# Two issues on one DMA queue change places: the key pack of one attention unit and the row-maxima load of the unit before it

### What is the reference?

```python
for l in range(LAYERS):                      # 6 layers, B = 4 sequences, T = 512
    keys = jnp.concatenate([past, x], axis=1)
    q, k, v = (x @ Wq.T + bq), (keys @ Wk.T + bk), (keys @ Wv.T + bv)   # split in 16 heads of 8
    scores = jnp.einsum('bqhd,bkhd->bhqk', q, k) / jnp.sqrt(HEAD_DIM)
    attn = jax.nn.softmax(jnp.where(valid, scores, neg), axis=-1)
    o = jnp.einsum('bhqk,bkhd->bqhd', attn, v).reshape(B, T, C) @ Wo[l].T + bo[l]
    x = _ln(x + o, ln1_g[l], ln1_b[l])
    ff = jax.nn.gelu(x @ W1[l].T + b1[l], approximate=False) @ W2[l].T + b2[l]
    x = _ln(x + ff, ln2_g[l], ln2_b[l])
...
x = x + _layernorm(_L0_attn_ref(_layernorm(x), ...))   # the layers above
x = x + _layernorm(_L0_ffn_ref(_layernorm(x), ...))    # token mix
x = x + _layernorm(_L1_attn_ref(_layernorm(x), ...))   # causal attention with gates
x = x + _layernorm(_L1_ffn_ref(_layernorm(x), ...))    # 3 of 8 experts per sequence
```

### What was edited?

In SyncE's loop over the slots the two `pack` loops now stand ahead of the `load_max` loop. Nothing else changes: no instruction is added or removed, and no wait.

```diff
             for g in range(TOTAL):
-                for half in range(2):
-                    for u in due(g, MAX0 + 10 + 8 * half, MAX0 + 12 + 10 * half):
-                        load_max(u, half)
                 for u in due(g, QP + 1):
                     pack(u, "q")
                 for u in due(g, KP + 1):
                     pack(u, "k")
+                for half in range(2):
+                    for u in due(g, MAX0 + 10 + 8 * half, MAX0 + 12 + 10 * half):
+                        load_max(u, half)
                 for l in loads_due(g):
                     load(l)
```

### Where does the old version spend its time?

The page is one execution under the profiler, slowest core; times in us unless marked ns, Lnnn a source line. Parts: engine busy times, 40 slices in busy tenths (PEclk is TensorE's granted clock), DMA queues, the critical chain, the costliest instruction groups (busy, mean ns, idle before and its releaser), DMA issues.

```text
span 1322.3 us, 46954 instructions
## 1 busy us (share of the span) xinstructions
PE 1049.7 (79%) x20080; PEld 725.7 (55%) x20080; DVE 801.6 (61%) x2451; ACT 779.2 (59%) x1419; POOL 404.7 (31%) x544
## 2 busy tenths in 40 slices
PE   1466999999999999988999899977667768887935
PEld 0245666666666666666666666655434335444513
DVE  2466667666666777775666766666477765643111
ACT  5144666666666666656666666665545757566531
POOL 4323233332323323322233333334444422202020
PEclk9578999999999999999999999989768979897957
DMA  4211212213211311131221321200201203010110
GB/s 133 48 51 51 50 52 51 52 51 87 51 37 44 85 46 46 41 85 51 51 52 51 87 52 51 52 11 16 36 14 37 42 12 97 11 50 9 49 56 9
DMA packets 72626, 64.79 MB, mean 49 GB/s; under 512 B 16226, under 2 KB 66914, under 8 KB 72418
## 3 DMA queue, kind: packets, MB, share of 16 engines
q1 hardware_dynamic: 72418, 61.78, 18.4%
HBM read 15.70 MB, written 1.05 MB: 13 GB/s over the span
## 4 chain that ended last, share of the span: by engine, by line
PE 46%; DVE 21%; ACT 14%; issue 8%; POOL 7%; SPq 2%; DMA 2%; POOLq 0%; ACTq 0%; DVEq 0%
DVE mx L1008 9%; PE d L647 7%; PE s L530 6%; PE a L511 5%; ACT probs L802 4%; PE d L730 3%; DVE ztok L1119 3%; PE a L637 3%; PE a L430 3%; PE d L430 3%; PE a L719 2%; PE d L557 2%; PE d L545 2%; PE d L464 2%; ACT L880 2%
## 5 line engine op out<-in xcount | busy, mean ns | idle before, releaser
L802 ACT ACTIVATE probs<-a 128x443 f32<-128x443 f32 (+2 forms) x736 | 358.3, 538 | 251.1 <-PE a L511 247.8
L1008 DVE TENSOR_REDUCE mx<-d 128x2 f32<-128x378 f32 (+1 forms) x768 | 346.4, 508 | 102.7 <-PE d L464 102.6
L530 PE MATMUL s<-probs,vals 128*32 128x189 f32 (+5 forms) x3968 | 193.1, 320 | 14.7 <-ACT probs L802 14.4
L530 PEld LDWEIGHTS s<-probs,vals 128*32 128x32 f32 x3968 | 122.9, 112 | 56.9 <-ACT probs L802 20.1
L511 PE MATMUL a<-qpack,kpack 64*64 64x189 bf16 (+4 forms) x3968 | 141.9, 242 | 0.0
L430 PE MATMUL d<-band,identb 64*64 64x252 bf16 x1152 | 89.6, 301 | 60.1 <-DVE mx L1008 44.5
L464 PE MATMUL d<-kpack,qpack 62*64 62x189 bf16 (+1 forms) x3072 | 128.2, 242 | 0.0
L1005 DVE TENSOR_REDUCE mx<-d 128x1 f32<-128x512 f32 (+7 forms) x256 | 98.3, 445 | 28.5 <-PE d L479 28.1
L1334 POOL TENSOR_SCALAR veps<-mv 128x4 f32<-128x4 f32 x48 | 11.0, 228 | 306.1 <-DVE mv L1109 306.0
L430 PE MATMUL a<-band,identb 64*64 64x252 bf16 x1152 | 83.8, 281 | 18.6 <-ACT probs L802 11.4
L637 PE MATMUL a<-xmid,w 128*128 128x512 f32 x192 | 94.4, 618 | 4.1 <-ACT hid L880 4.1
(11 more groups left out here) (180 smaller groups left out, 1926.4 us busy)
## 6 DMA issues: line engine op xcount, KB each, us to landing
kpack<-kparts SPq DMA_DIRECT2D x168, 128.2 KB, 2.9
qpack<-qparts SPq DMA_DIRECT2D x168, 128.0 KB, 3.2
qpack<-mrows SPq DMA_DIRECT2D x224, 4.0 KB
w<-in_w SPq DMA_DIRECT2D x12, 256.0 KB, 3.8
w<-in_wa SPq DMA_DIRECT2D x12, 256.0 KB, 3.1
w<-in_wb SPq DMA_DIRECT2D x12, 256.0 KB, 3.5
rowt<-in_rowt SPq DMA_DIRECT2D x6, 384.0 KB, 3.6
stream<-in_x SPq DMA_DIRECT2D x4, 256.0 KB, 4.9
```

The costliest lines, as they stand in the source:

```text
L530: mm = pe.matmul(s_ps[32 * j:32 * j + 32, q0:q0 + w - skip], vals[:, u % 2, at:at + 32], probs[:, n % SETS, j, col + skip:col + w], start= ...
L802: act.activation(probs[:, n % SETS, j, 0:width], a_ps[A.bank("exp", u, v, b)][:, 0:width], ACT.Exp, scale=SCALE).then_inc(a_emptied, 1)
L1008: red = dve.tensor_reduce(out[:, 2 * tb:2 * tb + 2], bank[:, 0:2 * width].rearrange("p (t k) -> p t k", k=width), AX.X, ALU.max)
```

### How fast was the old version?

| | |
|---|---|
| median of 3 runs | 1324.34 us (1324.06 to 1325.88) |
| the profiled execution's own time | 1324.06 us |
| span of the profiled execution | 1322.3 us |
| TensorE matmul busy | 79% of the span |
| VectorE busy | 61% |
| ScalarE busy | 59% |
| GpSimd busy | 31% |
| mean granted TensorE clock | 0.916 |

### What was expected?

TensorE and VectorE were taken to bound the kernel in turn, never SyncE's queue. A mean stall of 1.05 us less about 0.4 us slack left 0.65 us; 21 x 0.65 = 13.7 us gave 1338 us, range 1329 to 1349 us.

### Faster or slower?

Change in run time: +1.5%.

| | before | after |
|---|---|---|
| median of 4 runs each | 1325.11 us (1324.06 to 1329.06) | 1344.97 us (1343.77 to 1348.72) |
| ratio after to before | | 1.0149, 95% interval 1.0118 to 1.0180 |
| the profiled execution's own time | 1324.06 us | 1351.89 us |
| its span | 1322.3 us | 1350.1 us |

The changed kernel takes 19.9 us more. Its profiled execution was 6.9 us above the median of its timed runs, so its rows are read for where time goes, and the size of the whole is read from the timed runs.

The account below looks back on a forecast made before the run.

Parts of the forecast that it names:

- The mechanism: SyncE's queue: the load, behind the key-part wait and six pack issues, starts at 536.4 instead of 530.0 us; TensorE's scores wait.
- The key pack gains nothing: Key pack in SyncE's queue: still starts at about 532.4 us, since GpSimd writes the last key part until 532.41.
- The lateness of each unit: TensorE's stall before the scores: about 0.6 us, 1.6 us with a 4.75 us pack, 1.05 us as the mean.
- The slack: VectorE takes up the turned sums at 540.9 us, half done near 540.5: about 0.4 us hidden, 0.65 us stay.
- the forecast's 21 units: Some 21 units in full step, each losing 0.65 us: 13.7 us, or 22 us without the slack.

### Why was the prediction right, and where two of its terms were off?

The prediction was that the kernel gets slower, by 13.7 us to 1338 us (1329 to 1349), because the load of the row maxima comes late behind the key pack. The kernel got slower by 19.9 us, to 1344.97 us (ratio 1.0149, 1.0118 to 1.0180). The mechanism held, and the total was too small by two terms.

**Main cause.** SyncE issues all these DMAs in program order. After the swap the load waits until GpSimd has written the last key part, and then for the six issues of the key pack (3.8 to 5.3 us), so it starts 6 to 8 us later than before, although its own data are there as early as before. TensorE's idle time put down to this load rose from 5.1 us (2 waits) to 32.0 us (19 waits). Of these, 16.4 us lie in the units behind the first layer, which had none. The other 15.5 us lie in the first layer, which had 11.7 us of waits before, 6.6 of them for the key pack, and lost just 1.7 us. The order of the issues is the cause, as moves of the load alone show: behind the wait for the key parts but ahead of the six issues, the stalls for it in the banded units after the first layer went, and the kernel took 1334.3 us; behind four of the six issues it took 1333.5 us. Both still lose 5.7 to 7.6 us, in the units behind the first layer because the key pack now ends 2.2 us later and the maxima wait for it (10.7 and 4.0 us of waits that were not there before).

**The key pack gains nothing: right, but for the first layer.** In a unit behind the first layer, before, the load ended at 532.23 us and the last key part at 532.41, and the pack began at 532.48. After, the pack begins at the same distance from the query pack, 6.95 us against 6.94. In the first layer it did come forward (in unit 2 it began 4.9 us behind the query pack instead of 7.0), and the 6.6 us of waits for it went.

**The lateness of each unit: right as a mean.** The forecast was 1.05 us as the mean, 0.6 us with a short pack and 1.6 us with a long one of 4.75 us (its own terms give 1.5). The turn of the sums (eight matmuls that transpose them for VectorE) stands right behind the delayed scores. In 18 of the units 4 to 23 it came 14.4 us after the query pack before, and 14.7 to 16.7 us after; over all 20, each against its own time before, it was 1.08 us late on average (of which 0.05 are half-clock matmuls). With the shortest packs it was 0.3 us in some units and 0.7 in others, because the scores started 1.25 to 1.85 us after the end of the load's last issue and not always after 1.45. The 1.25 us came in every third unit (5, 8, 11 and so on); why is open. From the start of the last issue to the scores it was 2.06 us in one unit (301.18 to 303.24), and 1.7 to 2.3 us over all. The Trainium skill, "DMA: Bandwidth & Descriptors", section "Anatomy of one DMA — SWDGE (gpsimd) path", puts the fixed part of a DMA at about 2.0 us for those that GpSimd issues; this one is issued by SyncE, and its 1.7 to 2.3 us in the trace lie around that figure.

**The slack: too large.** The prediction took 0.4 us of each delay as hidden, as VectorE picked up the turned sums 0.4 us after half of that group of matmuls was thought done. VectorE in fact can start 0.70 us after the group's first matmul, as the unit shows in which it waited for it (303.70 to 304.40); before, it started after 0.96 us. So the slack was 0.26 us; where the turn was just 0.27 to 0.3 us late, VectorE started at most 0.03 us late. Over the forecast's 21 units the difference is 21 x 0.14 = 2.9 us.

**The clock: left out.** At four of the stalls (1.2 to 1.84 us) the granted clock fell to 1.2 GHz for a while, and the eight matmuls that turn the sums took 1.9 to 2.0 us instead of 1.09. In the banded units after the first layer the profiled execution has 20.4 us at 1.2 GHz, against 6.8 us before. There 21.6 us were lost, and 16.4 us of them are idle time for the load; about 5.2 us remain for the clock. That an idle TensorE brings this on was tested with longer stalls: with two more small DMAs in front of each load (1.25 us a pair) the kernel took 1405.1 us, with 85 us at 1.2 GHz in those units; with 20 small matmuls put into each stall (0.71 us), while the data came as late, it took 1385.6 us, with 27 us. That is 19.5 us for 58 us at half clock, 0.34 us for each, and by the same rate the 13.6 us more in the changed kernel are 4.6 us. By the stretch of the banded units alone (22.2 us shorter in the profiled executions) it is 0.38 for each, and 5.2 us. The Trainium skill, "TensorE: Matmul & The Clock Gate", section "Terms", takes the penalty as the throttled time times the share of the clock that is missing, here a half. By that rule, as an estimate, the 13.6 us would cost 6.8 us. The runs show less (19.5 us for 58, where the rule gives 29), and the measurement decides.

**The sum.** With the slack and the clock put right, 13.7 + 2.9 + 4.6 makes 21.2 us, against 19.9 us timed. Slack and time at half clock were read from single profiled executions, so a closer agreement isn't to be asked; and 21 units are one more than the 20 behind the first layer.

**What stays open.** Why one issue of a pack takes 1.5 us instead of 0.6 in some units, and which units that hits, was not studied; it decides how long the longest stalls are. The profiled execution of the changed kernel took 5.5 us more in one stretch of the causal stage, at a lower granted clock, though no load has moved there. All that lies behind the last banded unit's query pack took 476.3 us in the one trace of the kernel before, and 480.8 to 484.2 us in the five traces with another queue order, also in the one with no late load. It wasn't tried whether the order of the queue has a part in it.

### What carries over to other kernels?

On a queue that issues DMAs in program order, look at two things for each copy: when its data are ready, and how soon its reader starts. A copy whose data are ready early and whose reader comes first should not stand behind a wait for later data, nor behind a run of issues at 0.6 us each; moving what waits anyway to the front gains nothing. And cost a new stall on TensorE above its own length: here, in 4 of 19 units, stalls of 1.2 to 1.84 us came with matmuls at half clock, which made the loss about a third larger than the idle time.

### What was not expected of the hardware?

Two more DMAs of 4 KB for each unit, 1.25 us of queue time, cost 60 us over 23 units, or 2.6 us each: 33.1 us of it were more idle time, and most of the rest was that the same matmuls were busy longer at half clock (25.8 us in the units behind the first layer). Twenty small matmuls whose result is thrown away, 0.71 us in each stall, gave 19.5 us back. Stalls of nearly the same length differed: one of 1.36 us was followed by the full clock, one of 1.21 us by half of it, so no single stall tells whether the clock will fall.
